# Row tiles, expert weights and the last layer-1 attention steps in another order around the end of layer 0's last feed-forward

## Chip, cores and metric

One core of one Trainium2 chip runs the whole program in one launch. The metric is the device time of that launch in microseconds (us). The time of the kernel before is the median of 3 runs.

## The reference

Two transformer layers with adaptive layer norm on 8 batches of 256 tokens with 256 features. Cut to what matters:

```
h = layernorm(x) * (1 + ca) + sa;  x = x + ga * attention0(h)       # 32 heads of 8, rotary, causal
h = layernorm(x) * (1 + cb) + sb;  x = x + gb * ffn0(h)             # silu(h W1) * (h W3), Hadamard, W2 (1024 wide)
h = layernorm(x) * (1 + ca') + sa';  x = x + ga' * attention1(h)    # 16 equal heads of 128
h = layernorm(x) * (1 + cb') + sb'                                  # the "rows" of the experts
scores = softmax(h gate);  the 6 best of 16 experts, weights normalised
x = x + gb' * (sum of the 6 weighted experts + a shared expert twice as wide)
```

Every expert is `silu(h w13_g) * (h w13_u)`, 176 wide, and then `w2`.

## The kernel before

The program is written per engine: PE (matrix), DVE (vector), ACT (scalar), POOL (GpSimd) and SP (which only issues transfers). Each engine runs its own list in the order in which the code writes it, and semaphores tie the lists together. Nothing reorders them.

The work comes in three stretches. First come eight turns (`turn0`), one for each batch b, that weave layer 0's attention of one batch with layer 0's feed-forward of the batch before and the layer-1 steps of still earlier batches. Then comes the last feed-forward of layer 0 (batch 7), here called the final stretch: a loop over 24 slots i, three for each of 8 hidden tiles j. PE makes the products of tile j+1 (`gu0`) and the down products of tile j-1 (`down0`); ACT takes a tanh (`tanh0`), DVE finishes the hidden tile (`hidden0`, lines 1231 and 1232, "hid"), ACT copies its high part (line 827), POOL takes the low part (`low_tile`, line 663). Tables `FIN_PE`, `FIN_DVE` and `FIN_ACT` say after which slot an engine does a step of layer 1 for batch 6 (`A7`: attention) or batch 5 (`B5`: routing). For example `("wo", A7)` reads the output projection (line 1511), `("wo_add", A7)` scales it by the gate and adds it to x (lines 1518 and 1519), `("mean2", A7)` takes the statistics of batch 6 for its second norm (lines 1104 to 1107), and `("place", B5)` works out where batch 5's rows go (lines 1438 to 1443). The stretch ends with `down0` of tile 7 and `residual0(NB - 1)` on DVE (lines 1145 and 1150), which counts up `x_done_0f`: layer 0 is finished for all batches.

The third stretch is the experts. A counter q runs from -2. For q below 32 the shared expert works on 16 tiles u of 128 tokens, two halves for each tile (q = 2u and 2u+1); from q = 32 on, 112 expert tiles follow. For a shared tile SP loads the kept rows from DRAM (`load_shared`, line 591, four buffers "tile_rows"), PE transposes them (`xT`, line 2084), ACT copies the high part (`x_high`, line 1029), DVE takes the low part (`x_low`, line 1564, "hT_ffn_low"), PE makes the first product (`gate_up`, line 2025), and so on to a store of the result by SP (line 604). The tables `SH_PE`, `SH_DVE` and `SH_ACT` again place the layer-1 steps of batches 6 and 7 between the halves; the first of them on PE are the transposes of batch 6's second norm after `gate_up(0)` ("xn") and of batch 7's first norm after `gate_up(1)` ("xn_attn", both line 1606). POOL sends the rows of each batch to their experts by indirect transfers (`send`, line 692), 12 for a batch, once DVE has the places; an expert tile may be loaded only when all are sent.

Weights: the 32 half-experts lie in one area as high and low parts. Ten are loaded early or at the end; the other 22 come in four lots (`LOTS`, 4, 4, 6 and 8 halves, 1216, 1216, 1824 and 2432 KB) into an area that layer 0 used, so they wait for `x_done_0f`. From q = 6 on ACT and DVE split one half for each q (lines 1032 and 1391). Before the change these lots are issued on ACT's queue:

```
            act.wait_ge(L[0]["ffn"]["x_done"], NB)
            for n, (lo, hi) in enumerate(LOTS):
                act.dma_start(RAW[2 + n][:, :, 1, :], moe[:, lo:hi, :]).then_inc(ld_late[n], 16)
```

SP waits for the kept rows of batch 5 and for `x_done_0f` ahead of its first tile load, and PE waits for `x_done_0f` ahead of its first transpose of a tile.

Of the kernel before, what the change touches and what calls it, by code (L numbers as in the profile page):

```python
# [26 lines left out]
NB = 8  # L27
# [25 lines left out]
NSH = NB * TT * 2  # L53
# [138 lines left out]
def adaln_two_layers(nc, x, consts, routeb, routef, padrows, cT, wmod, wq, wk, wv, wo, w13, w2, wk1, wv1, bcol1, wo1,  # L192
                     bo1, gate, moe, gate_rows, hs, xs, acc, out):
    ctx = ExitStack()
    with ctx:
# [202 lines left out]
        LOTS = RAWS[2:]  # L398
# [59 lines left out]
        def before(jf):  # L458
# [18 lines left out]
                   11: [("route", B5)], 12: [("softmax", A7)], 14: [("route2", B5)], 18: [("wo", A7), ("wo_add", A7)],  # L477
                   19: [("place", B5)], 20: [("mean2", A7)]}
# [26 lines left out]
        def _(sp):  # L505
# [76 lines left out]
            keep_rows(NB - 3)  # L582
            sp.wait_ge(L[0]["ffn"]["x_done"], NB)
# [8 lines left out]

            for u in range(3):
                load_shared(u)
            gate_row(1, 0, NB - 1)
            for u in range(3, NTT):
                load_shared(u)
                if u == 5:
                    keep_rows(NB - 2)
                if u == 9:  # L600
                    keep_rows(NB - 1)
                y = u - 3
                sp.wait_ge(s["y1_done"], y + 1)
                sp.dma_start(acc[0][y * P:(y + 1) * P, :], YB[y % 2][:, :]).then_inc(sh_stored[y % 2], 16)
# [174 lines left out]
        def _(act):  # L779
# [265 lines left out]
            act.wait_ge(L[0]["ffn"]["x_done"], NB)  # L1045
            for n, (lo, hi) in enumerate(LOTS):
                act.dma_start(RAW[2 + n][:, :, 1, :], moe[:, lo:hi, :]).then_inc(ld_late[n], 16)  # L1047

            for q in range(-2, NSH + NT + 1):
                if q + 2 < NSH and q % 2 == 0:  # L1050
                    x_high((q + 2) // 2)
# [10 lines left out]
                n = late_at(q)  # L1062
# [20 lines left out]
        def _(dve):  # L1083
# [466 lines left out]
            residual0(NB - 1)  # L1550

# [14 lines left out]

            for q in range(-2, NSH + NT):
                if q + 2 < NSH and q % 2 == 0:
                    x_low((q + 2) // 2)
# [27 lines left out]
        def _(pe):  # L1597
# [500 lines left out]
            for i in range(3 * HT):  # L2098
                j = i // 3
                if i % 3 == 0 and j + 1 < HT:  # L2100
                    gu0(NB - 1, j + 1)
                if i % 3 == 1 and j > 0:
                    down0(NB - 1, j - 1)
                for what, b in FIN_PE.get(i, ()):
                    chain(what, b)
            down0(NB - 1, HT - 1)
            pe.wait_ge(L[0]["ffn"]["x_done"], NB)

            experts = {}
            for q in range(-2, NSH + NT + 1):  # L2110
                i = q - NSH
                if q + 2 < NSH and q % 2 == 0:
                    xT((q + 2) // 2)
# [80 lines left out]
```

## Time and profile before

| what | value |
|---|---|
| median of 3 runs | 1094.36 us (1089.26 to 1100.48) |
| the profiled execution, its time | 1090.15 us |
| the profiled execution, its span | 1088.4 us |
| busy: PE / weight loads of PE | 917.6 us (84%) / 732.8 us (67%) |
| busy: DVE / ACT / POOL | 699.9 us (64%) / 454.8 us (42%) / 452.7 us (42%) |
| granted TensorE clock, mean over the span | 0.904 of full speed |

Times in the views are us from the start of the span. A row of the timeline reads: start, duration, engine, line, operation, what it writes and reads, how many were merged; in brackets the idle time of the engine ahead of it and who ended it. A row of the windows view reads: stretch, its length, then busy time and count of PE, of PE's weight loads, of DVE, ACT and POOL, then the granted clock, the busy share of the transfer engines and GB/s. A row of the chain reads: start, duration, what.

### The profile page before, as it was taken

To read this page: it belongs to the slowest core of one execution; us is meant where nothing else is said; L and a number is where in the kernel's file an instruction comes from. 1 tells how busy PE (TensorE), PEld (TensorE's weight loads), DVE (VectorE), ACT (ScalarE), POOL (GpSimd) and SP (SyncE) were. 2 spreads that over 40 slices of the span, in tenths; PEclk is the share of its full clock that TensorE was granted. 3 is DMA by queue.
4 is the path that set the end of the run, shared out by engine and by line. 5 is a ranking of instruction groups with operands and counts; after the bars stand their busy time and mean duration, and the time that the engine had idled before them with its cause. 6 is when DMAs were issued, how large, how long until landed. Compare 5 with 4: busy or idle time off the path is not lost. (4 is left out here: it accounts for less than half of the span.)

```text
span 1088.4 us, 21153 instructions
## 1 busy us (share of the span) xinstructions
PE 917.6 (84%) x6577; PEld 732.8 (67%) x6577; DVE 699.9 (64%) x2192; ACT 454.8 (42%) x1120; POOL 452.7 (42%) x479
## 2 busy tenths in 40 slices
PE   1779979899889899899898969687889999999950
PEld 0435756657557567567666658686789999999950
DVE  0682746757828748648557456488677777777737
ACT  0224324263343443343433524255456555555530
POOL 0133014151352543443343344553237776667750
PEclk9877979999989889799899889699899999999985
DMA  9882752807400100101011011752457778777767
GB/s 363 309 268 80 236 171 88 267 13 235 139 34 17 45 33 28 33 34 33 29 36 38 24 35 56 277 177 98 142 145 123 137 134 136 134 132 128 126 110 258
DMA packets 73049, 133.33 MB, mean 123 GB/s; under 512 B 8144, under 2 KB 63312, under 8 KB 71520
## 3 DMA queue, kind: packets, MB, share of 16 engines
q1 hardware_dynamic: 42528, 50.69, 15.3%
q0 software_dynamic: 20736, 28.85, 15.2%
q10 hardware_dynamic: 9680, 52.45, 14.3%
q8 instruction: 59, 0.97, 0.4%
q14 instruction: 46, 0.38, 0.1%
HBM read 96.27 MB, written 77.64 MB: 160 GB/s over the span
## 5 line engine op out<-in xcount | busy, mean ns | idle before, releaser
L774 POOL DMA_INDIRECT ffn_sums<-tile_y,tile_index x112 | 174.9, 1561 | 107.7 <-DMA ffn_sums<-tile_y,tile_index 44.8
L2025 PE MATMUL psum<-moe_weights,hT_ffn_high 128*128 (+1 forms) x576 | 134.3, 357 | 9.8 <-DVE hT_ffn_low L1564 9.8
L1256 DVE TENSOR_REDUCE minus_max<-psum 128x2 f32<-128x512 f32 (+1 forms) x192 | 119.1, 683 | 27.3 <-PE psum L1866 18.0
L663 POOL TENSOR_TENSOR hid_low<-hid,hid_high 128x256 fp32r<-128x256 f32 x64 | 47.0, 735 | 184.2 <-ACT hid_high L827 184.2
L692 POOL DMA_INDIRECT expert_rows<-token_rows,places x96 | 100.8, 1050 | 49.2 <-DVE places L1443 24.9
L2025 PE MATMUL psum<-moe_weights,hid_high 88*128 (+1 forms) x576 | 105.2, 306 | 0.0
L2025 PEld LDWEIGHTS psum<-moe_weights,hT_ffn_high 128*128 128x128 f32 x576 | 93.3, 194 | 16.1 <-issue 7.7
L1327 DVE COPY ctx_raw<-psum 128x256 f32<-128x256 f32 x64 | 27.1, 424 | 117.2 <-PE psum L1921 117.2
L998 ACT ACTIVATE hid<-psum 128x176 f32<-128x176 f32 x144 | 45.7, 317 | 92.0 <-PE psum L2025 87.1
L1366 DVE SCALAR_TENSOR_TENSOR hid<-hid,psum 128x176 f32<-128x176 f32 x144 | 48.4, 336 | 48.4 <-ACT hid L998 48.3
L2025 PEld LDWEIGHTS psum<-moe_weights,hid_high 88*128 88x128 f32 x576 | 78.8, 194 | 0.5 <-issue 0.5
L1564 DVE TENSOR_TENSOR hT_ffn_low<-psum,hT_ffn_high 128x256 fp32r<-128x256 f32 x128 | 54.2, 423 | 30.0 <-ACT hT_ffn_high L1029 29.9
L2025 PE MATMUL psum<-moe_weights,hT_ffn_low 128*128 (+1 forms) x288 | 70.9, 328 | 0.0
L1619 PE MATMUL psum<-hT_ffn_high,w_high 128*128 128x256 f32 x256 | 61.1, 323 | 8.8 <-DVE hid L1232 5.3
L721 POOL TENSOR_SCALAR_AFFINE_SELECT probs<-probs 128x512 f32<-128x512 f32 x64 | 39.5, 637 | 64.3 <-ACT probs L966 52.7
L1861 PE MATMUL psum<-mask_bf,ident_bf 128*128 128x256 bf16 (+1 forms) x192 | 47.9, 326 | 18.3 <-DVE minus_max L1256 16.6
L2056 PE MATMUL psum<-ident,hid 128*88 128x128 f32 x288 | 55.9, 276 | 5.3 <-DVE hid_low L1381 5.1
L1006 ACT ACTIVATE hid_high<-psum 88x256 fp32r<-88x256 f32 x144 | 54.7, 380 | 13.5 <-PE psum L2056 13.1
L2084 PE MATMUL psum<-ident,tile_rows 128*128 128x128 f32 x256 | 52.2, 286 | 8.9 <-DMA tile_rows<-rows_kept 4.8
L1021 ACT ACTIVATE tile_y<-psum 128x256 f32<-128x256 f32 x112 | 43.0, 384 | 37.3 <-PE psum L2025 37.0
L2025 PE MATMUL psum<-moe_weights,hid_low 88*128 (+1 forms) x288 | 58.5, 285 | 0.0
L1619 PEld LDWEIGHTS psum<-hT_ffn_high,w_high 128*128 128x128 f32 x256 | 43.0, 207 | 18.8 <-DVE hid L1232 8.1
(269 smaller groups left out, 2273.4 us busy)
## 6 DMA issues: line engine op xcount, KB each, us to landing
expert_rows<-in_padrows ACTq DMA_DIRECT2D x8, 4608.0 KB, 24.9
tile_rows<-expert_rows SPq DMA_DIRECT2D x112, 144.0 KB
acc_rows<-ffn_sums SPq DMA_DIRECT2D x24, 256.0 KB, 6.0
ffn_sums<-in_padrows ACTq DMA_DIRECT2D x2, 2048.0 KB, 35.6
moe_raw<-in_moe ACTq DMA_DIRECT2D x3, 1216.0 KB, 7.0
moe_raw<-in_moe ACTq DMA_DIRECT2D x2, 1824.0 KB, 7.4
setup_area<-in_wmod SPq DMA_DIRECT2D x2, 1536.0 KB, 12.5
moe_raw<-in_moe ACTq DMA_DIRECT2D x1, 2432.0 KB, 25.8
```

The costliest lines, as they stand in the source:

```text
L663: po.tensor_tensor(HL[i][:, :], HB[i][:, :], HH[i][:, :].bitcast(F32), ALU.subtract)\
L692: po.indirect_dma_start(xs[:, :], bass.IndirectOffsetOnAxis(ap=IDX[par][:, tt, k:k + 1], axis=0), HR[:, par, tt, :], None).then_inc(sent[p ...
L774: po.indirect_dma_start(acc[i % SUMS][:, :], bass.IndirectOffsetOnAxis(ap=IX[:, i:i + 1], axis=0), YS[:, i % 4, :], None, compute_op=ALU.a ...
L1006: nc.scalar.activation(HH[q % 3][0:HK, :], BK[h_bank(q)][0:HK, 0:T], ACT.Copy, scale=0.5 if q < NSH else 1.0).then_inc(s["high"], 1)
L1256: dve.tensor_reduce(to, B_MAX[gg].rearrange("p (r t) -> p r t", r=REP if u == 0 else 2), AX.X, ALU.max, negate=True).then_inc(s["max_done" ...
L1366: dve.scalar_tensor_tensor(hid, hid, 1.0, bank[:, 0:INNER], ALU.add, ALU.mult).then_inc(s["act1"], 1)
L1564: dve.tensor_tensor(HFL[:, u % 2, :], BK[a_bank(u)][:, 0:D], HFH[:, u % 2, :].bitcast(F32), ALU.subtract)\
L1619: ins = mm(out, w[wi], m[mi], start=first, stop=last)
L1861: mm(bank, IDB[:, :], spread(mk, 1, heads), start=True, stop=False, skip_group_check=True)
L2025: ins = mm(out, x(k, xs_), w(k, ws), start=(first and n == 0), stop=(last and n == 5), skip_group_check=True)
L2056: ins = nc.tensor.transpose(BK[h_bank(q)][0:HK, k * P:(k + 1) * P], HB[q % 3][:, k * HK:(k + 1) * HK], ident)
L2084: ins = nc.tensor.transpose(BK[a_bank(u)][:, k * P:(k + 1) * P], XT[:, u % 4, k * P:(k + 1) * P], ident)
```

## The change

- SP issues the loads of tiles 0 to 2 right after the routing tables, ahead of the wait for batch 5's rows and ahead of `x_done_0f`.
- The four weight lots move from ACT's queue to SP's: lot 0 right after the wait for `x_done_0f`, then each after one more tile load (tiles 3, 4 and 5).
- PE transposes tile 0 ahead of `down0` of hidden tile 7, and waits for `x_done_0f` at q = 0 in place of q = -2; ACT waits for it at q = -1.
- DVE takes `x_low(0)` ahead of `residual0`. In `FIN_DVE` the read of batch 6's projection moves two slots later, its addition four, the placing of batch 5 three and the statistics three; so hidden tiles 6 and 7 come ahead of what they followed.

```
@@ tables
-  ... 18: [("wo", A7), ("wo_add", A7)], 19: [("place", B5)], 20: [("mean2", A7)]}
+  ... 20: [("wo", A7)], 22: [("place", B5), ("wo_add", A7)], 23: [("mean2", A7)]}
@@ SP
-            keep_rows(NB - 3)
-            sp.wait_ge(L[0]["ffn"]["x_done"], NB)
...
+            def load_weights(n):
+                lo, hi = LOTS[n]
+                sp.dma_start(RAW[2 + n][:, :, 1, :], moe[:, lo:hi, :]).then_inc(ld_late[n], 16)
             for u in range(3):
                 load_shared(u)
+            keep_rows(NB - 3)
             gate_row(1, 0, NB - 1)
+            sp.wait_ge(L[0]["ffn"]["x_done"], NB)
+            load_weights(0)
             for u in range(3, NTT):
                 load_shared(u)
+                if u < 3 + len(LOTS) - 1:
+                    load_weights(u - 2)
@@ ACT
-            act.wait_ge(L[0]["ffn"]["x_done"], NB)
-            for n, (lo, hi) in enumerate(LOTS):
-                act.dma_start(RAW[2 + n][:, :, 1, :], moe[:, lo:hi, :]).then_inc(ld_late[n], 16)
             for q in range(-2, NSH + NT + 1):
+                if q == -1:
+                    act.wait_ge(L[0]["ffn"]["x_done"], NB)
@@ DVE
-            residual0(NB - 1)
...
+            x_low(0)
+            residual0(NB - 1)
             for q in range(-2, NSH + NT):
-                if q + 2 < NSH and q % 2 == 0:
+                if -2 < q < NSH - 2 and q % 2 == 0:
                     x_low((q + 2) // 2)
@@ PE
+            xT(0)
             down0(NB - 1, HT - 1)
-            pe.wait_ge(L[0]["ffn"]["x_done"], NB)
...
+                if q == 0:
+                    pe.wait_ge(L[0]["ffn"]["x_done"], NB)
-                if q + 2 < NSH and q % 2 == 0:
+                if -2 < q < NSH - 2 and q % 2 == 0:
                     xT((q + 2) // 2)
```

DVE in the last slots of the final stretch, before the change, from just behind hidden tile 5 ("hid" is a hidden tile, "xn_attn" batch 6's projection, "places" batch 5's, "bn1f" batch 6's statistics):

```order
L1511 SCALAR_TENSOR_TENSOR xn_attn<-psum,softmax,bo 128x256 x2
L1518 TENSOR_TENSOR xn_attn<-xn_attn,gate_b 128x512
L1519 TENSOR_TENSOR residual<-residual,xn_attn 128x512
L1231 SCALAR_TENSOR_TENSOR hid<-hid,psum 128x256
L1232 TENSOR_TENSOR hid<-hid,psum 128x256
L1438 TENSOR_TENSOR r_place<-psum,route_base 128x32
L1439 TENSOR_TENSOR r_place<-r_place,r_selected 128x32
L1441 MAX r_places<-r_place 128x8 x2
L1443 TENSOR_SCALAR places<-r_places 128x16
L1104 BN_STATS bn1f<-residual 128x6 x2
L1106 BN_AGGR mv1f<-bn1f 128x2
L1107 BN_AGGR mv1f<-bn1f 128x2
```

The same place after the change (its line numbers are 7 higher here):

```order
L1238 SCALAR_TENSOR_TENSOR hid<-hid,psum 128x256
L1239 TENSOR_TENSOR hid<-hid,psum 128x256
L1518 SCALAR_TENSOR_TENSOR xn_attn<-psum,softmax,bo 128x256 x2
L1238 SCALAR_TENSOR_TENSOR hid<-hid,psum 128x256
L1239 TENSOR_TENSOR hid<-hid,psum 128x256
L1445 TENSOR_TENSOR r_place<-psum,route_base 128x32
L1446 TENSOR_TENSOR r_place<-r_place,r_selected 128x32
L1448 MAX r_places<-r_place 128x8 x2
L1450 TENSOR_SCALAR places<-r_places 128x16
L1525 TENSOR_TENSOR xn_attn<-xn_attn,gate_b 128x512
L1526 TENSOR_TENSOR residual<-residual,xn_attn 128x512
L1111 BN_STATS bn1f<-residual 128x6 x2
```

Hidden tile 6 now stands ahead of the projection and hidden tile 7 right behind it; the gate and the addition went behind the placing.

DVE at the end of the final stretch, before, from hidden tile 7 on ("rope_tmp" and the "residual" behind it are `residual0`, "hT_ffn_low" is `x_low(0)`, "bn1a" batch 7's statistics):

```order
L1231 SCALAR_TENSOR_TENSOR hid<-hid,psum 128x256
L1232 TENSOR_TENSOR hid<-hid,psum 128x256
L1145 TENSOR_TENSOR rope_tmp<-psum,gate_b_ffn 128x512
L1150 TENSOR_TENSOR residual<-residual,rope_tmp 128x512
L1564 TENSOR_TENSOR hT_ffn_low<-psum,hT_ffn_high 128x256
L1104 BN_STATS bn1a<-residual 128x6 x2
```

And after, from the end of batch 6's statistics on:

```order
L1113 BN_AGGR mv1f<-bn1f 128x2
L1114 BN_AGGR mv1f<-bn1f 128x2
L1569 TENSOR_TENSOR hT_ffn_low<-psum,hT_ffn_high 128x256
L1152 TENSOR_TENSOR rope_tmp<-psum,gate_b_ffn 128x512
L1157 TENSOR_TENSOR residual<-residual,rope_tmp 128x512
L1111 BN_STATS bn1a<-residual 128x6 x2
```

`x_low(0)` went from behind `residual0` to ahead of it, and no hidden tile is left here.

SP's list behind the load of the routing tables, before ("rows_kept<-token_rows" keeps a batch's rows, "tile_rows<-rows_kept" loads a tile, "gate_b" a gate row, "ffn_sums" stores a shared tile):

```order
L546 DMA rows_kept<-token_rows 128x2x256
L591 DMA tile_rows<-rows_kept 128x256 x3
L540 DMA gate_b<-gate_rows 128x256
L591 DMA tile_rows<-rows_kept 128x256
L604 DMA ffn_sums<-shared_y 128x256
L591 DMA tile_rows<-rows_kept 128x256
L604 DMA ffn_sums<-shared_y 128x256
L591 DMA tile_rows<-rows_kept 128x256
```

And after ("moe_raw" is a weight lot):

```order
L589 DMA tile_rows<-rows_kept 128x256 x3
L546 DMA rows_kept<-token_rows 128x2x256
L540 DMA gate_b<-gate_rows 128x256
L594 DMA moe_raw<-in_moe 128x4x608
L589 DMA tile_rows<-rows_kept 128x256
L594 DMA moe_raw<-in_moe 128x4x608
L612 DMA ffn_sums<-shared_y 128x256
L589 DMA tile_rows<-rows_kept 128x256
L594 DMA moe_raw<-in_moe 128x6x608
L612 DMA ffn_sums<-shared_y 128x256
L589 DMA tile_rows<-rows_kept 128x256
L594 DMA moe_raw<-in_moe 128x8x608
```

Three tile loads went ahead of the row that waits for batch 5, and the four lots stand between tile loads and stores of one queue; tile 6 is the next load behind the last lot.

## Rows read from the trace of the kernel before

**Rows 1.** Busy time by stage (the windows view), around the hand-over to the experts:
```profile
686.00:693.00 7.00, 0.77 (x3) 0.41 (x3) 0.81 (x3) 0.38 (x1) 1.04 (x1) 0.50 0.82 290
693.00:698.00 5.00, 5.00 (x20) 4.89 (x21) 3.11 (x11) 1.61 (x4) 3.25 (x5) 0.52 1.01 331
698.00:714.00 16.00, 15.57 (x113) 14.84 (x112) 10.22 (x44) 9.59 (x31) 7.59 (x8) 1.00 1.03 392
```

**Rows 2.** Chain that ended last, 683 to 713 us: start, us, what:
```profile
683.11 1.67 PE psum L1678 x6
...
685.52 0.70 DVE residual L1150
...
687.82 4.13 ACTq L1047
692.41 0.44 DVE hT_ffn_low L1564
692.89 2.13 PE psum L2025 x6
...
706.07 6.94 DMA tile_rows<-rows_kept
```

**Rows 3.** Timeline of DVE, 675 to 694 us:
```profile
675.72 0.88 DVE L1511 SCALAR_TENSOR_TENSOR xn_attn<-psum,softmax,bo 128x256 f32<-128x256 f32 x2 [1.40 <-PE psum L1754]
...
676.62 0.69 DVE L1518 TENSOR_TENSOR xn_attn<-xn_attn,gate_b 128x512 f32<-128x512 f32 x1
...
677.96 0.41 DVE L1231 SCALAR_TENSOR_TENSOR hid<-hid,psum 128x256 f32<-128x256 f32 x1
...
678.75 0.18 DVE L1438 TENSOR_TENSOR r_place<-psum,route_base 128x32 f32<-128x32 f32 x1
...
680.02 0.74 DVE L1104 BATCH_NORM_STATS2 bn1f<-residual 128x6 f32<-128x256 f32 x2
...
684.79 0.69 DVE L1145 TENSOR_TENSOR rope_tmp<-psum,gate_b_ffn 128x512 f32<-128x512 f32 x1 [2.99 <-PE psum L1678]
...
692.75 0.74 DVE L1104 BATCH_NORM_STATS2 bn1a<-residual 128x6 f32<-128x256 f32 x2
...
693.69 0.71 DVE L1118 TENSOR_SCALAR xn<-residual,mv1f,rstd1f 128x256 f32<-128x256 f32 x2
```

**Rows 4.** Timeline of ACT and POOL, 673 to 685 us:
```profile
673.24 0.38 ACT L820 ACTIVATE hid<-psum 128x256 f32<-128x256 f32 x1 [0.80 <-PE psum L1619]
...
677.09 0.39 ACT L820 ACTIVATE hid<-psum 128x256 f32<-128x256 f32 x1 [2.29 <-PE psum L1619]
...
679.36 0.72 POOL L663 TENSOR_TENSOR hid_low<-hid,hid_high 128x256 fp32r<-128x256 f32 x1 [3.75 <-ACT hid_high L827]
...
683.02 0.22 POOL L656 TENSOR_SCALAR ve1f<-mv1f 128x2 f32<-128x2 f32 x1
...
684.24 1.07 POOL L692 DMA_INDIRECT expert_rows<-token_rows,places  x1 [0.19 <-issue]
```

**Rows 5.** Timeline of PE, 694 to 723 us:
```profile
694.81 1.06 PE L1606 MATMUL psum<-ident,xn 128*128 128x128 f32 x4
...
697.83 0.60 PE L1606 MATMUL psum<-ident,xn_attn 128*128 128x128 f32 x4
...
713.05 0.44 PE L2084 MATMUL psum<-ident,tile_rows 128*128 128x128 f32 x2 [0.43 <-DMA tile_rows<-rows_kept]
...
722.68 0.38 PE L2084 MATMUL psum<-ident,tile_rows 128*128 128x128 f32 x2
```

**Rows 6.** Line 1047, the four loads on ACT's queue:
```profile
DMA to landing us min/median/max: 6.9/11.6/25.8
```

**Rows 7.** Line 1071, one load of 1824 KB on ACT's queue:
```profile
DMA to landing us min/median/max: 7.4/7.4/7.4
```

**Rows 8.** Timeline of SP, 711 us:
```profile
711.18 0.32 SPq L604 DMA_DIRECT2D ffn_sums<-shared_y  x1
```

**Rows 9.** Waits, 640 to 800 us: who, for whom, us, times, longest:
```profile
POOL expert_rows L692 <- DVE places L1443: 24.9, 2, 15.6
```

More of the change, by code:

```diff
@@ L476, in adaln_two_layers @@
         FIN_DVE = {0: [("mean2", B5), ("mean", A7)], 2: [("norm2", B5)], 3: [("norm", A7)], 8: [("max2", B5)], 10: [("max", A7)],
-                   11: [("route", B5)], 12: [("softmax", A7)], 14: [("route2", B5)], 18: [("wo", A7), ("wo_add", A7)],
-                   19: [("place", B5)], 20: [("mean2", A7)]}
+                   11: [("route", B5)], 12: [("softmax", A7)], 14: [("route2", B5)], 20: [("wo", A7)],
+                   22: [("place", B5), ("wo_add", A7)], 23: [("mean2", A7)]}
         FIN_ACT = {4: [("modulate2", B5), ("modulate", A7)], 7: [("kv", A7)], 9: [("exp2", B5)], 10: [("v", A7)],
```

## The prediction

> **What bounds the kernel now.** I read the windows by stage first [rows 1]. From 686 to 693 us PE is busy for 0.77 of 7.00 us and its granted clock is 0.50, the lower of its two levels (1.2 GHz; 1.00 is 2.4 GHz). DVE is busy for 0.81 us and ACT for 0.38 us, so nobody computes. From 693 to 698 PE is full, but still at 0.52; from 698 to 714 it is full at 1.00, while the transfer engines are full too (share 1.03, 392 GB/s). So the hand-over from layer 0's last feed-forward to the experts is a hole, and behind it comes a stretch in which both PE and the transfers are the limit.
>
> The chain of waits says what the hole is made of [rows 2]: the down products of the last hidden tile (683.11, 1.67 us), `residual0` on DVE to 686.22, then ACT issuing the four weight lots, the last of which alone holds ACT for 4.13 us to 691.95, and only then the copies of tile 0, with `x_low(0)` at 692.41 and `gate_up(0)` at 692.89. The tile loads wait for the same `x_done_0f`, but they are hidden behind ACT's issues.
>
> Further up DVE is what is late. The timeline of DVE [rows 3] shows it idle for 1.40 us up to 675.72, waiting for the projection, although the tanh of hidden tile 6 ended at 673.62 and that of tile 7 at 677.48 [rows 4]. It takes tile 6 at 677.96 only, and `residual0` then waits for the rest of the way to PE (2.99 us, to 684.79).
>
> **The change part by part.** I follow DVE, since every other engine is ready ahead of it in the new order. Costs are from start to start in the old timeline.
>
> Hidden tile 6 goes into the idle time ahead of 675.72: no cost. The projection is read from 675.72 to 676.62 as before (0.90). Hidden tile 7 then waits for its tanh, to 677.48, and costs 677.96 to 678.75 = 0.79: done at 678.3. The placing costs 678.75 to 680.02 = 1.27 (679.6). The gate and addition cost 676.62 to 677.96 = 1.34 (680.9), the statistics 692.75 to 693.69 = 0.94 (681.8; the same operation there), `x_low(0)` 692.41 to 692.75 = 0.34 (682.2). `residual0` costs 684.79 to 686.22 = 1.43, so `x_done_0f` comes at 683.6 in place of 686.2 [rows 2 to 4].
>
> Are the others in time? POOL's low part of tile 7 ends 0.61 + 0.72 after the hidden tile (678.75 to 680.08 in the old order), so at 679.6. Tile 0's transposes (0.44 at the row of tile 4, [rows 5]) and the down products (1.67) end by 681.8, ahead of `residual0` at 682.2. Tile 0 itself was loaded long before; that load is free, as SP only waits there and the transfers are three of 128 KB. If it were late, PE would hold the last down products too, since the transposes now stand ahead of them.
>
> So `gate_up(0)` starts 0.48 behind the start of `x_low(0)`, at 682.3 in place of 692.89 [rows 2]. What is late next is batch 6's second norm on DVE: batch 7's statistics (0.94, from 683.6) and the norm (0.71, [rows 3]) end at 685.3. POOL has its factor by then: 681.8 + 1.22 (683.02 to 684.24, [rows 4]) = 683.0. PE's transposes of it therefore start at 685.3 against 694.81 [rows 5]: **9.5 us earlier**. From there to 697.83 the old order needs 3.02 us of PE at the lower clock; batch 7's norm must not be later than 685.3 + 3.0 = 688.3. POOL does two sends first (1.07 each and a gap, some 2.8 for both; estimate from the one row), then 1.22: 687.0, and DVE 0.71: 687.7. It holds.
>
> The weight lots cost ACT nothing any more, and this is part of the 9.5. SP pays instead, and queued behind each lot on SP are the next tile load and store. Tile 4 waited 0.43 us for its load at 713.05 while the old lots ran [rows 5]; in the new order lots 0 and 1 lie ahead of it and should be done: **0.4 us** gained. Then tile 6. PE asks for it at 722.68 - 9.9 = 712.8. Lot 3 goes out behind the second store (711.18 - 9.5 = 701.7, [rows 8]) and a tile load, at 702.6. Bounds for its landing: 7.4 x 2432/1824 = 9.9 us, from a lot that ran alone [rows 7], so 712.5 and no wait; or the 25.8 us that it took behind the other three [rows 6], so 728.4. The nearest row is the whole train: before, it ended at 687.8 + 25.8 = 713.6 with the engines full. Now it starts 2.6 earlier but with lots 2 and 3 issued late, for which I allow 2.5 of idle transfers (an estimate: lots 0 and 1 are 2432 of 6688 KB and, with the sends, done some 11 us after they start at 392 GB/s, and lot 2 goes out at 697). That gives 713.5, and tile 6 right behind it at 713.9: PE waits **1.1 us**.
>
> Here the trace and a rule can be weighed. Tile 4's load, alone on SP's queue while the lots were on ACT's, landed 6.94 us after its issue at 706.07 [rows 2]. The Trainium skill (DMA: Bandwidth & Descriptors, Queues, rings and completion order) says that a transfer engine takes turns between queues but works through one queue in order; by that rule a tile on its own queue would get past the lots and one behind lot 3 would not, so the move to SP's queue would cost tile 6 its turn. The trace shows no such privilege: 6.94 us is about the time that the lots still had to run. By the row tile 6 would land 6.94 behind its issue at 707.0, at 713.9, the value that I have; by the rule it would have landed earlier on the old queue, with no wait, and the sum would be 1.1 better there.
>
> Sum: 9.5 + 0.4 - 1.1 = 8.8 us. Everything behind it moves along, since each later step waits for one of these: POOL stands idle for 15.6 us ahead of the last twelve sends [rows 9], so its train is not the limit. Against the profiled execution: 1090.15 - 8.8 = 1081.35. That execution lies 4.2 us below the median of the runs, 1094.36, from which I forecast: 1094.36 - 8.8 = **1085.6 us**, 0.8% less.
>
> **The rivals.** *More than that.* With the hole gone PE may keep the upper clock. Then the 3.0 us up to 697.83 shrink by half, but batch 7's norm at 687.7 ends the wait: 0.6 more. If lot 3 also lands in time: 9.5 + 0.4 + 0.6 = 10.5, so 1083.9. For it: PE's idle pieces are now 1 us or so each in place of the hole. Against it: PE still waits for DVE, at 681.8 and again at 684.5. The Trainium skill (TensorE: Matmul & The Clock Gate, Part 1) says that the clock is granted by how busy PE has lately been; the trace agrees, with 0.50 through the hole and 0.52 for the first 5 us of full work behind it.
>
> *Nothing is left.* The later stretch may run to something that the hand-over doesn't move, as POOL's train of sends. Then 1094.4. Against it stand the 15.6 us of waiting for DVE's places [rows 9].
>
> *Slower.* Lot 3 holds up the tiles on its queue: if it again takes 25.8 us from issue to landing, tile 6 comes at 728.8 in place of 722.68, and everything behind is 6.1 us late: 1100.5. It decides from where tile 6 lands later than 722.7, or 20 us after lot 3's issue. For it: the two now share a queue, and transfers are full there. Against it: the 25.8 us held three other lots and twelve sends.
>
> *The change doesn't do what it says.* Where tile 0's buffer or its load were late, the transposes would hold PE; its rows were kept long ago, and I give this no chance of its own.
>
> **How the numbers follow.** Forecast 0.62, more 0.18, nothing left 0.13, slower 0.07. The runs of before spread by 1%, and that is about what a measurement of this kernel can tell from no change; a median may lie 5 us to either side. Range: from 1083.9 less 6 to 1094.4, which is 1078 to 1094. Faster by over 1% (10.9 us) needs the second case or a lucky median on top of the first: 0.23. Slower by over 1% is only the far end of the last case: 0.04. Within 1%: 0.73.
>
> **What would show it.** Right: ACT issues no lots, DVE shows hidden tile 6 ahead of the projection and no idle time from 677.5 to `residual0`, `x_done_0f` some 2.6 us earlier, `gate_up(0)` some 10 us earlier, batch 6's transposes 9.5, a short wait for a load at tile 6 and none at tile 4, and the first of the last twelve sends 8 to 10 us earlier. Wrong: a wait of PE for tile 1 or 3, for the split of a late half (ACT at line 1032 waiting for a lot), or a later send.

## The result, and the profile after

| | before | after |
|---|---|---|
| median of 20 runs each, on the same chip | 1096.96 us (1089.26 to 1102.57) | 1092.82 us (1082.95 to 1096.56) |
| ratio after / before, 95% interval | | 0.9951 (0.9932 to 0.9970) |
| the profiled execution, its time | 1090.15 us | 1095.55 us |
| the profiled execution, its span | 1088.4 us | 1093.6 us |

By the ratio the change saves 0.49%, 5.4 us of 1097, with an interval of 3.3 to 7.5 us; the two medians of the table lie 4.1 us apart. The forecast was 8.8 us, 0.8%, so the gain is a half to six tenths of it. The time lies in the range that was given, but near its upper end, which stood for no gain at all. That says little for the sum, which has to be mended.

The profiled execution of after is longer than that of before, although its runs are faster. The difference arises in layer 0, where the change touches nothing. Counted at the same tanh of a hidden tile, after is 2.7 us behind before at 218.6 us, 8.3 us behind at 247.1 and 8.6 us at 677.1. The windows of 222 to 242 us show that place of layer 0 at another granted clock (after first, then before; columns as in [rows 1]):

```profile
222.00:232.00 10.00, 10.00 (x49) 6.46 (x48) 5.94 (x17) 4.93 (x10) 5.03 (x9) 0.50 0.13 30
232.00:242.00 10.00, 10.00 (x48) 6.57 (x48) 0.67 (x4) 4.28 (x7) 3.48 (x6) 0.65 0.01 2
```
```profile
222.00:232.00 10.00, 8.86 (x62) 5.41 (x61) 4.58 (x11) 5.37 (x12) 6.30 (x11) 0.83 0.10 29
232.00:242.00 10.00, 9.68 (x104) 5.53 (x106) 4.27 (x10) 8.10 (x17) 4.91 (x8) 1.00 0.00 1
```

So two single executions can't be compared by their spans. Below, every time with a plus sign is counted from DVE's read of batch 6's projection in the same execution. That is the first row of [rows 3], 675.72 us in before, and 684.36 us in after.

The timeline of DVE in after shows the new order:

```profile
682.88 0.41 DVE L1238 SCALAR_TENSOR_TENSOR hid<-hid,psum 128x256 f32<-128x256 f32 x1
...
684.36 0.88 DVE L1518 SCALAR_TENSOR_TENSOR xn_attn<-psum,softmax,bo 128x256 f32<-128x256 f32 x2 [0.61 <-PE psum L1762]
686.15 0.42 DVE L1238 SCALAR_TENSOR_TENSOR hid<-hid,psum 128x256 f32<-128x256 f32 x1 [0.92 <-ACT hid L828]
...
690.63 0.39 DVE L1569 TENSOR_TENSOR hT_ffn_low<-psum,hT_ffn_high 128x256 fp32r<-128x256 f32 x1
690.94 0.68 DVE L1152 TENSOR_TENSOR rope_tmp<-psum,gate_b_ffn 128x512 f32<-128x512 f32 x1
691.65 0.69 DVE L1157 TENSOR_TENSOR residual<-residual,rope_tmp 128x512 f32<-128x512 f32 x1
...
693.33 0.70 DVE L1125 TENSOR_SCALAR xn<-residual,mv1f,rstd1f 128x256 f32<-128x256 f32 x2
```

Hidden tile 6 fills the gap ahead of the projection, tile 7 waits 0.92 us for its tanh, and from 686.15 to the norm DVE never waits. `x_done_0f` comes at +7.98, where it came at +10.50 [rows 2].

The timeline of PE in after, from tile 0 on:

```profile
688.10 0.38 PE L2092 MATMUL psum<-ident,tile_rows 128*128 128x128 f32 x2
...
691.08 0.91 PE L2033 MATMUL psum<-moe_weights,hT_ffn_high 128*128 128x352 f32 x4 [1.76 <-DVE hT_ffn_low L1569]
...
694.18 1.09 PE L1614 MATMUL psum<-ident,xn 128*128 128x128 f32 x4 [1.86 <-DVE xn L1125]
...
697.25 1.06 PE L1614 MATMUL psum<-ident,xn_attn 128*128 128x128 f32 x4
...
727.19 0.69 PE L2092 MATMUL psum<-ident,tile_rows 128*128 128x128 f32 x2 [3.71 <-DMA tile_rows<-rows_kept]
...
737.97 1.09 PE L1614 MATMUL psum<-ident,xn 128*128 128x128 f32 x4 [2.93 <-DVE xn L1125]
```

`gate_up(0)` starts at +6.72 in place of +17.17 [rows 2], and the transposes of batch 6's second norm at +9.82 in place of +19.09 [rows 5]. Of the hole of [rows 1] two waits for DVE are left, 1.76 us at 691.08 and 1.86 us at 694.18. But at 727.19, tile 6, PE stands for 3.71 us for a load, and at 737.97 for another 2.93 us for batch 7's second norm. The chain that ended last runs through that load (start, us, what):

```profile
716.72 0.33 SPq L612
717.15 10.00 DMA tile_rows<-rows_kept
727.19 0.69 PE psum L2092 x2
```

The timeline of SP shows what stood ahead of it on its queue (L594 a weight lot, L589 a tile, L612 a store, L546 batch 6's rows):

```profile
692.37 0.38 SPq L594 DMA_DIRECT2D moe_raw<-in_moe  x1
692.80 0.50 SPq L589 DMA_DIRECT2D tile_rows<-rows_kept  x1
693.35 0.44 SPq L594 DMA_DIRECT2D moe_raw<-in_moe  x1
706.30 0.32 SPq L612 DMA_DIRECT2D ffn_sums<-shared_y  x1
706.74 0.36 SPq L589 DMA_DIRECT2D tile_rows<-rows_kept  x1
707.14 0.46 SPq L594 DMA_DIRECT2D moe_raw<-in_moe  x1
...
712.69 0.93 SPq L594 DMA_DIRECT2D moe_raw<-in_moe  x1
713.66 0.58 SPq L546 DMA_DIRECT2D rows_kept<-token_rows  x1
```

Lot 2 goes out 13.8 us after lot 1, since the first store waits for its result ahead of it. Lot 3 follows at 712.69 and lands after 12.0 us, at 724.7. Transfers stand half idle meanwhile, and then are full while PE stands, as the windows of after show:

```profile
698.00:704.00 6.00, 6.00 (x39) 5.86 (x38) 2.86 (x10) 3.20 (x11) 4.48 (x6) 0.84 1.00 392
704.00:708.00 4.00, 4.00 (x31) 3.81 (x30) 1.44 (x5) 2.19 (x7) 3.09 (x4) 1.00 0.47 151
...
724.00:726.00 2.00, 0.00 (x0) 0.00 (x0) 1.35 (x3) 0.00 (x0) 1.70 (x2) 1.00 1.02 383
726.00:732.00 6.00, 4.81 (x22) 4.51 (x23) 1.40 (x4) 1.08 (x4) 2.12 (x3) 0.72 0.26 93
732.00:738.00 6.00, 3.07 (x23) 2.78 (x21) 5.80 (x16) 2.81 (x7) 2.21 (x3) 0.95 0.15 44
738.00:746.00 8.00, 8.00 (x37) 7.87 (x37) 3.75 (x10) 3.35 (x11) 3.12 (x4) 0.50 0.32 107
746.00:748.00 2.00, 2.00 (x11) 1.95 (x10) 1.13 (x2) 1.08 (x5) 0.00 (x0) 0.59 0.01 4
```

The same place of the work in before has one pause, for batch 7's second norm, and a short stretch at the lower clock:

```profile
718.00:730.00 12.00, 10.88 (x76) 10.18 (x74) 10.07 (x26) 7.83 (x21) 8.81 (x9) 1.00 0.44 146
730.00:732.00 2.00, 0.16 (x1) 0.19 (x2) 1.94 (x6) 0.00 (x0) 1.72 (x3) 0.98 0.02 7
732.00:736.00 4.00, 3.97 (x19) 3.65 (x18) 1.73 (x5) 1.76 (x5) 3.00 (x4) 0.58 0.33 122
736.00:746.00 10.00, 8.87 (x66) 8.24 (x66) 7.69 (x31) 6.66 (x20) 0.00 (x0) 1.00 0.24 78
```

After has two pauses, and after the second PE is full at 0.50 for 8 us. The table below follows the start of PE's transposes of some tiles (tile 16 is the first expert tile); in brackets the wait for its load. It holds the experiments of the next section too, by the first part of their names. Each line is one profiled execution, and the ratio is to the kernel before on the same chip.

| kernel | tile 4 | tile 6 | tile 7 | tile 8 | tile 11 | tile 14 | tile 16 | ratio (95%) |
|---|---|---|---|---|---|---|---|---|
| before | +37.33 (0.43) | +46.96 | +51.83 | +62.10 | +80.72 | +105.15 | +114.40 | 1 |
| after | +28.77 | +42.83 (3.71) | +49.33 | +61.23 | +79.61 | +100.96 | +109.17 | 0.9951 (0.9932 to 0.9970) |
| e1 | +28.65 | +40.24 | +45.12 | +55.44 | +74.14 | +96.71 | +105.10 | 0.9912 (0.9882 to 0.9943) |
| e2 | +28.70 | +38.90 | +46.31 (2.39) | +53.80 | +73.71 | +95.93 | +104.75 | 0.9917 (0.9888 to 0.9945) |
| e3 | +31.77 | +41.97 | +46.83 | +57.51 | +75.89 | +97.18 | +105.40 | 0.9896 (0.9862 to 0.9930) |
| e4 | +33.70 | +47.11 (3.05) | +54.69 | +64.95 | +83.07 | +106.26 | +115.02 | 0.9998 (0.9973 to 1.0024) |
| e5 | +34.67 (5.89) | +46.15 | +51.01 | +60.98 | +79.39 | +102.65 | +111.46 | 0.9978 (0.9949 to 1.0006) |
| e6 | +29.97 | +42.93 (2.61) | +49.25 | +61.15 | +79.42 | +100.88 | +109.08 | 0.9981 (0.9959 to 1.0003) |
| e7 | +30.71 (1.92) | +41.80 | +46.67 | +55.78 | +74.75 | +97.31 | +105.52 | 0.9942 (0.9918 to 0.9965) |
| e8 | +28.64 | +38.91 | +43.78 | +54.63 | +72.73 | +95.89 | +104.64 | 0.9910 (0.9878 to 0.9942) |
| e9 | +29.98 | +40.16 | +48.00 (2.82) | +55.32 | +73.96 | +97.35 | +105.56 | 0.9919 (0.9890 to 0.9948) |
| e10 | +29.30 | +39.49 | +45.99 (1.47) | +53.45 | +73.01 | +97.21 | +105.40 | 0.9929 (0.9897 to 0.9962) |
| e11 | +28.77 | +42.77 (3.65) | +49.32 | +61.21 | +79.60 | +100.96 | +109.17 | 0.9944 (0.9913 to 0.9975) |
| e12 | +33.77 | +43.96 | +50.19 (1.20) | +59.17 | +77.86 | +100.29 | +108.77 | 0.9971 (0.9942 to 0.9999) |

In after the gain is 8.6 us at tile 4, 4.1 at tile 6, 2.5 at tile 7 and 0.9 at tile 8. At tile 11 it is 1.1, and at tile 16 it stands at 5.2, near the 5.4 of the ratio. So 4.1 us come back between tiles 11 and 16: before needs 33.7 us for them, after 29.6, and the twelve others 29.5 to 32.4. There the mean clock falls for some 10 us in before (0.66 from 775 to 785 us), in after (0.69 from 764.4 to 774.4) and in e2, each time at another place of the work, and the runs do not tell whether the change has a part in that.

### The profile page after: what moved, and what is told of

It reads as the page before. It is cut to its first block and busy times, and to the rows that moved or that the text cites. A ratio compares the mean times of both kernels' runs of the same rounds, so it can differ in the third digit from the quotient of the medians.

```text
span 1093.6 us, 21152 instructions
## 1 busy us (share of the span) xinstructions
PE 924.9 (85%) x6577; PEld 738.1 (67%) x6577; DVE 699.7 (64%) x2192; ACT 456.4 (42%) x1120; POOL 451.3 (41%) x479
## 5 line engine op out<-in xcount | busy, mean ns | idle before, releaser
L1569 DVE TENSOR_TENSOR hT_ffn_low<-psum,hT_ffn_high 128x256 fp32r<-128x256 f32 x128 | 54.2, 423 | 27.0 <-ACT hT_ffn_high L1037 26.9
L1627 PE MATMUL psum<-hT_ffn_low,w_high 128*128 128x256 f32 x256 | 56.1, 304 | 0.0
```

The source lines that it names most:

```text
L1569: dve.tensor_tensor(HFL[:, u % 2, :], BK[a_bank(u)][:, 0:D], HFH[:, u % 2, :].bitcast(F32), ALU.subtract)\
L1627: ins = mm(out, w[wi], m[mi], start=first, stop=last)
```

## The experiments

The theory is that the hand-over gained nearly what was forecast, and tile 6 behind lot 3 gave it back. The first rivals are that the later stretch takes the gain up whatever the queue does, and that the lots cost the same on any queue.

**e1: lots 2 and 3 earlier.** SP issues lots 1 and 2 behind tile 3 and lot 3 behind tile 4.

```
-                if u < 3 + len(LOTS) - 1:
-                    load_weights(u - 2)
+                if u == 3:
+                    load_weights(1)
+                    load_weights(2)
+                if u == 4:
+                    load_weights(3)
```

> The changed kernel with lot 2 issued right behind lot 1 (after tile 3) and lot 3 behind tile 4; nothing else. Times are counted from DVE's read of batch 6's projection, since layer 0 ahead of it ran 8.6 us later in the profile after than in that of before. In the changed kernel tile 6 waits 3.7 us for its load (+42.8 us), the transfer engines stand nearly idle between lots 1 and 2, and the first expert tile is transposed at +109.2 (before: +114.4). Theory (the lots go out too late, and tile 6 is queued behind the last of them): no wait of PE for a load above 0.5 us at tiles 3 to 7, tile 6 at +39 to +40, the last twelve sends start at +70 to +72 (changed kernel: +74.7), whole time 3 to 5 us below the changed kernel, so a ratio to before of 0.990 to 0.992. Rival (any tile that shares SP's queue with the lots is held up): a wait of 3 us or more moves to tile 4 or 5, and the ratio stays at 0.994 to 0.996. Second rival (the wait at tile 6 is hidden by a later one, the send train or a late half): tile 6 comes in time, but the last sends start at +74 to +75 again and the ratio stays at 0.995.

Tile 5 waits 1.12 us, more than the theory had, and tile 6 not at all. The last twelve sends start at +69.2 (after: +74.7), tile 16 is 4.1 us earlier than in after, and the ratio is 0.9912. So the later stretch does not take up the gain of a tile 6 in time. The wait sits at the tile behind the last lot; it is smaller here, but e5 shows that an earlier lot is not enough for that.

**e2: lot 3 behind tile 6.**

```
-                if u < 3 + len(LOTS) - 1:
+                if u < 5:
                     load_weights(u - 2)
+                if u == 6:
+                    load_weights(3)
```

> The changed kernel with lot 3 issued behind tile 6 in place of tile 5, so that tile 7 and not tile 6 stands behind it. Theory: tile 6 comes in time at +39, tile 7 is asked for at some +44 and waits 1 to 4 us, lot 3 still lands ahead of its first use (q = 20), ratio to before 0.992 to 0.995. Rival (tile 6 was late for another reason than lot 3): tile 6 at +42 or later again, ratio as in the changed kernel.

Tile 6 no longer waits. Tile 7, now behind the lot, waits 2.39 us, and yet tile 16 is 4.4 us earlier than in after. The timeline of PE in e2 shows why that wait is cheap:

```profile
720.37 0.69 PE L2094 MATMUL psum<-ident,tile_rows 128*128 128x128 f32 x2 [2.39 <-DMA tile_rows<-rows_kept]
722.62 1.05 PE L1616 MATMUL psum<-ident,xn 128*128 128x128 f32 x4
```

The transposes of batch 7's second norm, for which PE stands 2.93 us in after, come right behind tile 7 and do not wait here. The load's wait lies where PE would stand for DVE anyway. At tile 6 it does not: the projection of batch 7, from which that norm is made, is still ahead of PE, so both pauses are paid.

**e3: the lots on ACT's queue, at ACT's wait at q = -1.** Everything else is as in the changed kernel.

```
@@ SP
-            load_weights(0)
...
-                if u < 3 + len(LOTS) - 1:
-                    load_weights(u - 2)
@@ ACT
                 if q == -1:
                     act.wait_ge(L[0]["ffn"]["x_done"], NB)
+                    for n, (lo, hi) in enumerate(LOTS):
+                        act.dma_start(RAW[2 + n][:, :, 1, :], moe[:, lo:hi, :]).then_inc(ld_late[n], 16)
```

> The changed kernel with the four lots issued on ACT's queue again, all at its wait for layer 0's end; every other part of the change stays. ACT is held by the issues for some 5.7 us again, now in front of the tanh of half 0. Theory: the first product still starts at +6.7 (changed kernel), but ACT's tanh of half 0 comes only some 5.5 us behind layer 0's end, the transposes of batch 6's second norm still at +9.8, PE then waits 2 to 4 us for half 0, and tile 4, alone on SP's queue, still waits for the lots to end: 1 to 4 us at tile 4, none at tile 6. Ratio to before 0.992 to 0.997. Rival (the queue is what held tile 6): tiles on SP's own queue get past the lots, no wait for a load above 0.5 us, and the ratio is 0.990 or lower despite ACT's issues.

The rival holds. ACT is held for 5.95 us, and tile 4 is 3.0 us later than in after. But no tile waits for a load, tile 16 is 3.8 us earlier than in after, and the ratio is 0.9896. Against before, 9.0 us are gained with the lots on the old queue: the change needs no move of the lots to SP. Line 1055 of e3, which issues the four lots on ACT's queue, then SP's timeline (the load of tile 4) and PE's (its transposes):

```profile
L1055 ACTq DMA_DIRECT2D moe_raw<-in_moe x4: 427/523/4380, 688.8 to 690.3; - x4
...
DMA to landing us min/median/max: 6.6/13.6/24.9
```
```profile
706.12 0.39 SPq L589 DMA_DIRECT2D tile_rows<-rows_kept  x1
```
```profile
712.52 0.38 PE L2091 MATMUL psum<-ident,tile_rows 128*128 128x128 f32 x2
```

The lots run until 690.3 + 24.9 = 715.2. Tile 4, issued at 706.12, is transposed at 712.52 without a wait, so it landed at most 6.4 us after its issue and 2.7 us or more ahead of the lots' end.

**e4: only the lots on SP.** The kernel before, with the lots taken off ACT and put on SP's queue as in the change; the table and tile 0 stay as before.

```
@@ ACT
-            for n, (lo, hi) in enumerate(LOTS):
-                act.dma_start(RAW[2 + n][:, :, 1, :], moe[:, lo:hi, :]).then_inc(ld_late[n], 16)
@@ SP
             gate_row(1, 0, NB - 1)
+            load_weights(0)
             for u in range(3, NTT):
                 load_shared(u)
+                if u < 3 + len(LOTS) - 1:
+                    load_weights(u - 2)
```

> The kernel before with one part of the change: the four lots on SP's queue, at the places that the changed kernel gives them, tile loads and all orders as before. ACT is free at layer 0's end, so tile 0's copies follow its transposes at once: the first product starts at some +14.3 in place of +17.2 (before), 2.9 us earlier. Theory: these 2.9 us and the 0.4 us wait at tile 4 are gained, and 2 to 4 us are lost again at tile 6, which stands behind lot 3: ratio to before 0.997 to 1.002. Rival (the moved lots are what gains most): 0.995 or lower.

Tile 4 is 3.6 us earlier than in before; tile 6 then waits 3.05 us, and at tile 8 the kernel is 2.9 us later than before. The ratio is 0.9998: of the move of the lots alone, in this order, the runs show no gain, as the theory had it.

**e5: lots 1 to 3 all behind tile 3.**

```
-                if u < 3 + len(LOTS) - 1:
-                    load_weights(u - 2)
+                if u == 3:
+                    for n in range(1, len(LOTS)):
+                        load_weights(n)
```

> The changed kernel with lots 1, 2 and 3 issued together behind tile 3. It takes away the idle time of the transfer engines, but puts tile 4 behind all lots. If the idle transfers were the whole fault: no wait above 1 us anywhere and a ratio to before of 0.990 to 0.992. If it is which tile stands behind the last lot: the train of lots takes some 25 us from the first issue (before: 27.4), so tile 4 is asked for at +28.8 and comes at +32 to +34, a wait of 3 to 5 us at tile 4 in place of tile 6, and a ratio of 0.993 to 0.997.

Tile 4 stands behind the lots, and the wait moves there: 5.89 us, more than the 3 to 5 that the second reading gave. SP's timeline and PE's in e5:

```profile
702.26 1.52 SPq L589 DMA_DIRECT2D tile_rows<-rows_kept  x1
```
```profile
714.63 0.69 PE L2093 MATMUL psum<-ident,tile_rows 128*128 128x128 f32 x2 [5.89 <-DMA tile_rows<-rows_kept]
```

The last lot, issued at 690.5, landed 23.4 us later, at 713.9; the tile followed 0.7 us behind it, 12.4 us after its own issue. This and e3 are nearly the same train of lots, with the tile on the same queue and on another: 12.4 us against 6.4 or less.

**e6: the old table.** The changed kernel with `FIN_DVE` of before.

```
-                   11: [("route", B5)], 12: [("softmax", A7)], 14: [("route2", B5)], 20: [("wo", A7)],
-                   22: [("place", B5), ("wo_add", A7)], 23: [("mean2", A7)]}
+                   11: [("route", B5)], 12: [("softmax", A7)], 14: [("route2", B5)], 18: [("wo", A7), ("wo_add", A7)],
+                   19: [("place", B5)], 20: [("mean2", A7)]}
```

> The changed kernel with the old order of DVE's steps in the final stretch (the projection's read and addition after slot 18, the placing after 19, the statistics after 20); early tiles, early x_low and lots on SP stay. It prices the table alone. Theory: in the old order hidden tile 7 ends 6.1 us behind the read of the projection in place of 4.2, PE's last down products begin at some +7.4 and layer 0 ends at +10.5 (changed kernel: +8.0); x_low(0) can be taken at some +6.1, the first product starts at +6.6, and batch 6's second norm is 2.5 us later than in the changed kernel: transposes of tile 1 at +13.2, first expert tile 1 to 3 us later than in the changed kernel, ratio to before 0.996 to 0.999. Rival (the table gives nothing, since tile 6 waits for its load anyway and takes up what is lost ahead of it): tile 6 at +42.8 to +44 again and a ratio within 0.002 of the changed kernel's.

`x_done_0f` is 2.5 us later (+10.50) and tile 4 1.2, but tile 6 comes at +42.93 as in after, with a wait that is 1.1 us shorter, and tile 16 is the same. As long as tile 6 waits for its load, the table earns nothing in the profile. So tile 6 is where the rival put it. The ratio, 0.9981, fits the theory better; it is above that of after, but the intervals overlap, so this part stays open.

**e7: lots 0 to 2 on ACT's queue at q = -1, lot 3 at q = 3.**

```
+                for n, (lo, hi) in enumerate(LOTS):
+                    if q == (-1, -1, -1, 3)[n]:
+                        act.dma_start(RAW[2 + n][:, :, 1, :], moe[:, lo:hi, :]).then_inc(ld_late[n], 16)
```

> The run before with the lots on ACT's queue, except that lot 3 is issued at q = 3 in place of q = -1, so that ACT issues only three lots in a row. There ACT was held for 5.95 us, 4.38 of it by lot 3 alone, and tile 2 was transposed at +20.5 in place of +17.4 (counted from the read of batch 6's projection). Theory (rows on their own queue get past the lots; the only cost left of ACT's queue is being held): ACT is held for some 1.5 us, tile 2 at +17.4 to +18.0, no wait of PE for a load above 0.5 us at tiles 3 to 7, tile 6 at +39 to +40, the first expert tile at +102 to +104, ratio to before 0.986 to 0.990. Rival (it was the early train that helped tile 4, not the queue): lot 3 now ends later and tile 5 or 6 waits 1 us or more, first expert tile at +105 or later, ratio 0.990 to 0.993.

ACT is held for 1.54 us only, but tile 4 waits 1.92 us, which neither the theory nor the rival had. It was issued at 698.54, 0.8 us behind lot 3, and landed 8.5 us later, at 707.03, while lot 3 landed at 711.8. So a tile on its own queue got past a lot, but it took longer than most: the median of after's 16 tile loads is 2.9 us. Tile 16 comes at +105.52, as in e3; the ratio is 0.9942, above that of e3 with overlapping intervals, and why it would be higher stays open.

**e8: tiles 4 to 6 each ahead of the next lot, stores (and the keeping of rows) two steps later.**

```
-                if u < 3 + len(LOTS) - 1:
-                    load_weights(u - 2)
+                if 4 <= u <= 6:
+                    load_weights(u - 3)
...
+                if u >= 5:
+                    store_shared(u - 5)
```

> The changed kernel with everything on SP's queue as there, but the loads two steps further ahead of the stores: tiles 3 and 4 ahead of lot 1, tile 5 ahead of lot 2, tile 6 ahead of lot 3, each as soon as its buffer is free (stores and the keeping of rows stay where they were in time). Theory (on one queue only the place behind the last lot costs): no tile is asked for while a lot stands ahead of it, the lots end some 25 us behind layer 0's end, no wait for a load above 0.5 us, tile 6 at +39 to +40, first expert tile at +103 to +105, ratio to before 0.987 to 0.992. Rival (on SP's queue the lots cost something beyond the tile's place): a wait above 1 us at tiles 3 to 7 all the same, ratio 0.993 or more.

The theory holds: no tile waits for a load. Tile 16 comes at +104.64, as in e2, and the ratio is 0.9910.

**e9 and e10: e2 without one part.** e9 is e2 with the old table. e10 is e2 with tile 0's transposes, its low part and the waits of PE and ACT back behind `x_done_0f`.

```
@@ e9
-                   ... 20: [("wo", A7)], 22: [("place", B5), ("wo_add", A7)], 23: [("mean2", A7)]}
+                   ... 18: [("wo", A7), ("wo_add", A7)], 19: [("place", B5)], 20: [("mean2", A7)]}
@@ e10
-            x_low(0)
             residual0(NB - 1)
...
-            xT(0)
             down0(NB - 1, HT - 1)
...
-                if q == 0:
+                if q == -2:
                     pe.wait_ge(L[0]["ffn"]["x_done"], NB)
```

> e2 (lot 3 behind tile 6) with the old table of DVE's last slots put back. Theory: what the table earns (2.5 us of x_done, 1.3 us at tile 4 in e6 against after) is visible at the end as soon as tile 6 no longer waits for its load: tile 4 at +30.0 from the read of batch 6's projection, tile 6 at some +40.2 with no wait, tile 16 at some +106.0 where e2 has +104.75; ratio to before some 0.993. Rival: the table is worth nothing beyond layer 0's end, the later stretch takes it up: tile 16 at +104.8 as in e2, ratio 0.992.

> e2 (lot 3 behind tile 6) with PE, ACT and DVE taking tile 0 only behind x_done again, as before the change; SP's early tile loads, the lots on SP and the new table stay. Theory: the preparation of tile 0 is a term of its own: gate_up(0) some 3.9 us behind x_done (as in e4) at +11.9 where e2 has +6.7, tile 4 at some +31.2 (e2 +28.7), tile 16 at some +107.2 (e2 +104.75), ratio some 0.994. Rival: batch 6's second norm is what is late next anyway, so the early tile is hidden: tile 4 within 0.5 us of e2's +28.7, tile 16 at +104.8, ratio 0.992.

Both came out between theory and rival. e9 has tile 4 at +29.98 and tile 16 0.8 us behind e2. In e10 `gate_up(0)` is at +9.17, not at +11.9 as its theory had it: SP's early load stays, so tile 0 is there when `x_done_0f` comes, and `gate_up(0)` follows 1.5 us behind. Tile 4 is 0.6 us behind e2 and tile 16 0.65. Each part by itself is worth under 1 us at the end.

**e11: batch 6's rows behind tile 6.** In after these 256 KB lie on SP's queue between lot 3 and tile 6, and the tile landed 2.5 us behind the lot.

```
-                if u == 5:
+                if u == 6:
                     keep_rows(NB - 2)
```

> The changed kernel with the keeping of batch 6's rows (256 KB on SP's queue, issued 713.66 behind lot 3, landed some 726.1) moved from behind tile 5's load and lot 3 to behind tile 6's load. Theory: tile 6 landed 2.5 us behind lot 3, not right behind it, because those rows lie between them; PE's wait for tile 6 falls from 3.7 us by 0.7 (256 KB at 390 GB/s) to 1.4 us, to some 2.3 to 3.0 us. Rival: tile 6 waits for lot 3 alone: the wait stays within 0.3 us of 3.7. The ratio can't tell them apart (some 0.994).

The rival holds: the wait is 3.65 us. The tile came 1.0 us behind lot 3 here, but lot 3 itself took 13.4 us in place of 12.0, so that tile 6 came at the same place. Where the kept rows stand does not change when the tile lands.

**e12: e4 with lot 3 behind tile 6.**

```
@@ e4's loop on SP
-                if u < 3 + len(LOTS) - 1:
+                if u < 5:
                     load_weights(u - 2)
+                if u == 6:
+                    load_weights(3)
```

> The kernel before with only the lots moved to SP's queue (as e4), lot 3 behind tile 6's load (as e2); old table, tile 0 behind x_done. Theory: the parts of the change cover for one another at the end: leaving out the table or the early tile 0 alone cost 0.8 and 0.65 us at tile 16 (e9, e10), leaving out both costs what the hand-over shows, 5.0 us at tile 4 (+33.7 as in e4 against e2's +28.7): tile 6 at some +43.9 without a wait, tile 16 at some +109.7 (before +114.4), ratio some 0.996. Rival: the two parts are worth little together too: tile 16 within 1.5 us of e2's +104.75, ratio 0.992 to 0.993, and the whole gain is the lots' alone.

Tile 16 comes at +108.77, 4.0 us behind e2, where leaving out the table alone costs 0.8 and tile 0 alone 0.65; a sum of 1.45. The time is near the theory's, but it does not show that the two parts cover for one another, since e12 lacks a third part that e9 and e10 keep: SP's early loads. Tile 0 is loaded only behind `x_done_0f`, and PE waits for it:

```profile
694.61 0.66 PE L2092 MATMUL psum<-ident,tile_rows 128*128 128x128 f32 x2 [3.67 <-DMA tile_rows<-rows_kept]
```

`gate_up(0)` comes 3.9 us behind `x_done_0f`, against 1.5 in e10. These 2.4 us and the 1.45 are together near the 4.0 that are lost, so the three parts may as well simply add up. No run leaves out two of them alone.

## Why the prediction was right or wrong

**The hand-over: right.** ACT issues no lots, hidden tile 6 fills DVE's gap, and nobody waits for tile 0. `x_done_0f` is 2.5 us earlier (forecast 2.6), `gate_up(0)` 10.45 (10.6), batch 6's transposes 9.3 (9.5), and batch 7's first norm is in time as worked out: PE does not stand ahead of 697.25. Tile 4's wait of 0.43 us is gone. Tile 0's transposes start at +3.74 without a wait, so the change does what it says.

**"Everything behind it moves along": 1.3 us too high.** At tile 4 the gain is 8.6, where 9.9 was forecast. It falls from 9.2 to 8.0 between tiles 1 and 2, which take 6.80 us in place of 5.55. PE works there at the lower clock: 0.50 from 694 to 699, as the row shows, where in before 1.00 is reached at 698 [rows 1], as soon as batch 7's first norm is transposed; in after that transpose is at 697.25 and the clock is still low behind it.

```profile
694.00:699.00 5.00, 4.82 (x20) 4.75 (x21) 2.47 (x8) 1.84 (x5) 4.08 (x6) 0.50 0.97 344
```

**The wait at tile 6: the step that failed.** It is the term of 1.1 us in the sum: the wait measured 3.71 us, and 3.3 us that came behind it were put at nothing. The gain is 8.6 us at tile 4; 0.6 are lost up to tile 5, 3.9 up to tile 6 and 3.3 up to tile 8, which leaves 0.9. The sum has "tile 6 right behind it at 713.9: PE waits 1.1 us"; it was 3.71. By the sum the lots would end at +37.8; they ended at +40.3. Lots 2 and 3 went out some 1.5 us later than the sum had them (+22.8 and +28.3 against +21.3 and +26.9), as everything did from tile 2 on, and lot 3 took 12.0 us in place of 10.9. The train ran for 32.3 us, from 692.37 to 724.7, with 10.23 MB moved in all at 316 GB/s, against 27.4 us, 9.77 MB and 357 GB/s in before. The 0.46 MB more are 1.3 us at 357 GB/s; the other 3.6 are the slower rate, for which 2.5 were allowed. The row of 704 to 708, with a share of 0.47, is where lot 2 had not gone out, as SP stood in front of the first store. And the tile came 2.5 us behind lot 3, where 0.4 was allowed; of this e11 shows only that the tile lands no earlier with the kept rows behind it. Against it, PE asked 2.0 us later than the sum had it. So a wait at tile 6 behind lot 3 was rightly foreseen and its size was off: tile 6 landed 14.5 us after lot 3's issue, where the forecast had 11.3 and the slower rival, which is the same mechanism, more than 20.

**What comes behind a wait: left out.** The sum took the wait at its own length. From tile 6 to tile 8 after needs 18.40 us and before 15.14, 3.3 us more, with the clock at 0.72 from 726 to 732 and at 0.50 from 738 to 746. The three other kernels that wait at tile 6 need as long (17.84 in e4, 18.22 in e6, 18.44 in e11); the nine others, which do not wait there, need 14.0 to 15.7. So the 3.3 us go with the wait at tile 6; that the lower clock makes them is read from these rows and not tested by itself. Taking the wait at tile 6 away (e1, e2, e8) brings 4.1 to 4.5 us at tile 16, and ratios of 0.9910 to 0.9917, which are 9 to 10 us: about the 8.8 of the sum. That after itself still gained 4 to 5 us owes much, by these profiles, to the 4.1 us between tiles 11 and 16. The sum has no step for them, so that part of the gain was luck.

**The queue: wrong.** The prediction concludes from tile 4's 6.94 us [rows 2] that a tile on its own queue has no privilege, and so gave the wait at tile 6 the same size on either queue. That row can't tell: the load was issued when the lots had only some 7 us to run (687.82 + 25.8 = 713.6, [rows 2, 6]), so both readings gave the same time. e3 and e5 tell it apart, with 6.4 us or less against 12.4, and e7 with a tile that landed 4.8 us ahead of a lot issued before it. This is what the Trainium skill states (DMA: Bandwidth & Descriptors, Queues, rings and completion order: turns between queues, order within one); these runs agree with it. By it the lots should have stayed off the queue of the tiles, as in e3. There tile 4 is the load that shows it: tile 6 was issued at 716.54 only, when the lots had ended, so its missing wait is owed to the early train and not to the queue.

**The rivals.** *More than that*: PE did not keep the upper clock (0.50 from 694 to 699), and lot 3 was late. *Nothing is left*: not so, the interval ends at 0.9970. The waiting of POOL for DVE's places is there as in [rows 9]:

```profile
POOL expert_rows L700 <- DVE places L1450: 26.4, 2, 17.0
```

But the first of the last twelve sends comes only 1.1 us earlier (+74.70 against +75.81), where 8 to 10 were given; the waits at tile 6 and for batch 7's second norm lie ahead of it, and in e1, without the first, it comes 6.6 us earlier. *Slower*: its mechanism came, at a part of its price.

**What stays open.** Why tile 6 landed 2.5 us behind lot 3; whether the 4.1 us that after wins between tiles 11 and 16 belong to the change; how the parts of the hand-over add up; and what keeps e7's ratio above that of e3. e1, e2, e3, e8, e9 and e10 come out at 0.990 to 0.993, below after's 0.9951. Only e3's interval lies clear of after's, by little, and theirs overlap, so none is shown to be the best.

## What to carry to other kernels

Put bulk loads that nobody waits for yet on another queue than small loads that somebody waits for; where they must share one, put each small load ahead of the next bulk one, and no store that waits for a result ahead of either. Price a new wait with what the engine does behind it: a load behind the last lot cost 3.7 us and 3.3 us more behind it at tile 6, and little at tile 7, where PE had to stand for DVE anyway. Before parts of a change are credited, alone or together, leave out exactly those parts: e12 left out three at once, and what it lost can't be laid to any two.

## What the runs showed of the hardware that was not expected

- A 128 KB tile on its own queue landed within 6.4 us of its issue (e3) and after 8.5 us (e7) beside lots on another queue, and after 12.4 us behind the same train on one queue (e5).
- After a pause of about 3 us PE's clock was back at 1.00 within some 4 us in before (0.58 from 732 to 736, 1.00 behind it), while in after, where the same pause came 8 us behind another of 3.7 us, PE was full at 0.50 for 8 us.
- The issue of the last of four lots in a row held whichever engine made it: ACT for 4.13 us in before [rows 2] and 4.38 in e3, SP for 3.2 in e5. In after, where it goes out by itself, it held SP for 0.93.
- The same code of layer 0 ran at a clock of 0.50 in one execution and 0.83 in another (222 to 232 us); from 218.6 to 247.1 us one fell 5.6 us behind the other, as much as the whole change is worth.
